# Index loads of the gather ring moved two steps later on SyncE, in all four edge passes

## The edit

The call of `indices` leaves `gather` and becomes a stage of SyncE of its own, with a lag two larger than that of the gather: the load for group g + 5 (g + 8 in the third pass) is issued at step g + 2 of SyncE, not g, in the passes with lag 0, and at g + 6, not g + 4, in the third. Its wait for the rows of group g - 1, its size and its number stay as they were. In its step it stands behind the other loads named ahead of it in the list.

```diff
         def gather(self, g, s_free, s_ahead=None, lead=0):
-            self.indices(g)
             u = g.at(self.slots)
...
-            ps.run([(0, gather), (1, load_queries), (2, queries_to_edges), (5, sums), (6, ps.add(0)), (4, message),
+            ps.run([(0, gather), (1, load_queries), (2, ps.indices), (2, queries_to_edges), (5, sums), (6, ps.add(0)), (4, message),
...
-            ps.run([(0, gather), (0, load_attr), (1, hidden), (3, sums), (2, weighted), (4, ps.add(0)), (4, ps.add(1)),
+            ps.run([(0, gather), (0, load_attr), (2, ps.indices), (1, hidden), (3, sums), (2, weighted), (4, ps.add(0)), (4, ps.add(1)),
...
-            ps.run([(0, load_emb), (4, gather), (1, hidden1), (3, hidden2), (5, weights), (7, sums), (2, silu1), (4, silu2),
+            ps.run([(0, load_emb), (4, gather), (6, ps.indices), (1, hidden1), (3, hidden2), (5, weights), (7, sums), (2, silu1), (4, silu2),
...
-            ps.run([(0, gather), (0, load_far), (1, load_resets),
+            ps.run([(0, gather), (0, load_far), (1, load_resets), (2, ps.indices),
```

## What the kernel has to compute

```python
edge_index = jnp.stack([src, dst])
x = _layernorm(x + L0(x, edge_index, ...))            # Q[dst], K[src], V[src]: exp(clip(dot)) weights
x = _layernorm(x + L1(x, edge_index, edge_attr_64))   # (x[src] + edge_msg) * edge_weight
x = _layernorm(x + L2(x, edge_attr_3, edge_weight))   # tensor product of x[src] with directions
x = _layernorm(x + L3(x, src, dst))                   # softmax over f_src[src] + f_dst[dst], times f_v[src]
```

## The kernel as it stood

| | before |
|---|---|
| time, median of 3 runs | 5845.81 us (5832.2 to 5847.98) |
| profiled execution, time / span | 5826.29 us / 5822.2 us |
| TensorE matmul / VectorE / ScalarE / GpSimd busy, share of the span | 71% / 57% / 48% / 56% |
| first pass, window 143 to 1424 us: TensorE / GpSimd busy, share of DMA | 771.59 us / 731.33 us, 0.64 |
| second pass, 1600 to 2800 us | 845.70 us / 734.34 us, 0.29 |
| third pass, 2950 to 4230 us | 1084.05 us / 765.47 us, 0.18 |
| fourth pass, 4400 to 5722 us | 1028.47 us / 733.45 us, 0.60 |

### Its profile

One profiled execution on the slowest core, in us unless ns is written; L12 is line 12 of the kernel. 1 busy time (PEld: TensorE's weight loads), 2 busy tenths in 40 slices (PEclk: granted clock), 3 DMA queues, 4 the chain that ended last, 5 costly groups with the idle time before them and its releaser, 6 DMA issues. The chain is left out here.

```text
span 5822.2 us, 102400 instructions
## 1 busy us (share of the span) xinstructions
PE 4162.3 (71%) x25659; PEld 3789.0 (65%) x25659; DVE 3303.1 (57%) x7522; ACT 2791.5 (48%) x7180; POOL 3267.7 (56%) x3433
## 2 busy tenths in 40 slices
PE   4656665556367767677778888888867777777776
PEld 4555555556366666666757667777767777777776
DVE  3544554445543333333656666666657777777778
ACT  2555555555431111111445555555536666666666
POOL 4555555554566666666466666565635555555552
PEclk7787777778577777777867887777779999999998
DMA  6666666665332222222121111111136656566653
GB/s 197 186 177 178 181 184 173 176 174 171 79 89 65 66 65 65 66 66 66 31 58 45 45 45 45 44 44 45 44 118 175 174 171 176 172 176 174 174 172 98
DMA packets 645300, 676.46 MB, mean 116 GB/s; under 512 B 126720, under 2 KB 511294, under 8 KB 645054
## 3 DMA queue, kind: packets, MB, share of 16 engines
q0 software_dynamic: 132928, 327.04, 21.4%
q1 hardware_dynamic: 511390, 347.67, 20.7%
q10 hardware_dynamic: 864, 0.39, 0.0%
HBM read 583.98 MB, written 89.08 MB: 116 GB/s over the span
## 5 line engine op out<-in xcount | busy, mean ns | idle before, releaser
L971 DVE TENSOR_TENSOR acc<-acc,banks 128x256 f32 x3120 | 1300.2, 417 | 1820.2 <-remote 1088.2
L878 POOL DMA_INDIRECT e_rows<-fsv_t,e_index x771 | 728.6, 945 | 581.0 <-issue 202.2
L878 POOL DMA_INDIRECT xt<-up_t,e_index x799 | 757.9, 949 | 499.8 <-issue 244.3
L878 POOL DMA_INDIRECT e_rows<-kv_t,e_index x771 | 728.4, 945 | 548.3 <-issue 285.5
L878 POOL DMA_INDIRECT e_rows<-x_t,e_index x771 | 729.8, 947 | 449.2 <-issue 214.3
L941 PE MATMUL banks<-xt,e_rows 128*128 128x128 f32 x3328 | 628.3, 347 | 273.2 <-issue 242.0
L941 PEld LDWEIGHTS banks<-xt,e_rows 128*128 128x128 f32 x3328 | 566.7, 255 | 324.5 <-issue 293.7
L1063 PE MATMUL banks<-e_q_rows,e_sel_t 128*128 128x128 f32 x1664 | 324.0, 356 | 569.1 <-issue 269.2
L1206 ACT ACTIVATE e_rows<-banks,e_rows 128x128 f32<-128x128 f32 x832 | 233.4, 373 | 943.9 <-remote 683.1
L1063 PEld LDWEIGHTS banks<-e_q_rows,e_sel_t 128*128 128x128 f32 x1664 | 280.8, 255 | 606.8 <-issue 470.5
L941 PE MATMUL banks<-xt,e_msg 128*128 128x128 f32 x3328 | 560.5, 326 | 147.3 <-issue 141.6
(11 more groups left out here) (192 smaller groups left out, 7641.6 us busy)
## 6 DMA issues: line engine op xcount, KB each, us to landing
e_q_rows<-q_t SPq DMA_DIRECT2D x832, 64.0 KB
sel_d<-e_sel_t SPq DMA_DIRECT2D x208, 256.0 KB
e_sel_t<-sel_d SPq DMA_DIRECT2D x208, 256.0 KB
e_far<-fdst_t SPq DMA_DIRECT2D x832, 64.0 KB
e_near<-near_d SPq DMA_DIRECT2D x208, 128.0 KB
xt<-in_attr_rows SPq DMA_DIRECT2D x208, 128.0 KB
e_resets<-reset_d SPq DMA_DIRECT2D x208, 128.0 KB
xt<-up_t,e_index POOLq DMA_INDIRECT x799
```

What stands on the lines that cost most here:

```text
L878: G.indirect_dma_start(out=self.rows[0:n, u, i, 0:self.width], out_offset=None, in_=self.table, in_offset=bass.IndirectOffsetOnAxis(ap=ind ...
L971: V.tensor_tensor(to, to, new, ALU.add).then_inc(self.s_added[i], 1)
```

## Expected

It took TensorE to bound the second and third pass, while in the first TensorE waits 181.4 us for query rows. Bunching added 23 us to 5845.8, giving 5869 us; it predicted 5868 us, range 5815 to 5930 us.

## On the chip

The kernel now needs 10.1% more time.

The changed kernel takes 6428.5 us (median of 8 runs, 6408.27 to 6450.2) where the kernel before takes 5836.9 us on the same chip: a ratio of 1.1012, 95% interval 1.0992 to 1.1032. The engines do the same work as before, in a longer span. First the page of the changed kernel: the span, the busy time of each engine, and the gathers of the fourth and the first pass with GpSimd's idle time before them.

A forecast was written before the change was run, and what follows sets the result against it.

The forecast's parts named there:

- What moves: First and fourth pass: GpSimd stands still 13 to 15 us once in every five groups, then issues 20 gathers back to back.
- Rows in time: Gathers' lead falls from about seven groups to four or five, over 25 us; landing and four gathers need some 10 us.
- The term that failed: Bunched gathers in first and fourth pass delay loads feeding TensorE: 0.3 us at each of about 78 index loads, 23 us.
- The way back: Rival: pauses after bunches repay other loads; 5845 us or down to 5820; chances 0.31 within 0.3%, 0.28 faster.

## Afterwards

### Why the prediction was wrong

The main cause of the loss is that GpSimd, held once in every five groups by the later index load, issues its gathers mostly in runs of 16, and that the other engines nearly stop behind the fourth to eighth gather of a run (in the fourth pass VectorE is busy 0.99 of the time of the first four gathers and 0.03 to 0.09 of that of the others). The number that shows it: with the late index load kept and GpSimd let go group by group, the kernel took 1.0028 times the time of the kernel before; with the index load in its old place and GpSimd held once in five groups until TensorE had done the group four earlier, 1.138 times. In the fourth pass of the changed kernel GpSimd spends 579 us on gathers behind the fourth of a run, before 163 us (463 and 130 gathers so placed, times 1.25 us). Over both passes, in the changed kernel and in the four others that were slower than the kernel before, the loss is 0.77 to 0.90 of what this time grew by.

- *What moves.* The prediction had GpSimd wait 13 to 15 us once in five groups in the first and fourth pass, and then issue its gathers back to back. In kind it does: 538.1 us in 37 waits in the fourth pass, 14.5 us each, and 292.1 us in 27 waits in the first, 10.8 us each, shorter than predicted. The 20 gathers come as 16 and, after some 4 us, four more. The second and third pass were to lose nothing; they changed by 9.5 and -1.4 us.
- *Rows in time.* The prediction held that a lead of four or five groups is enough for the rows to land. It is: with every gather in both passes held to a lead of four groups the ratio was 1.0028.
- *The term that failed.* The bunching was priced at 0.3 us for each of about 78 index loads, 23 us in all. It cost 557.5 us in the two passes, 7.1 us for each. The ground given was four destination-row loads that took 7.56 us in a run and 2.04 us ahead of one, read as loads that reach TensorE late. No row bears the 0.3 us: the difference of these two is 5.52 us, and 78 times that is 431 us. The mechanism was also another one: in a run SyncE itself is held up, and TensorE, ScalarE and VectorE nearly stand too. In the first pass TensorE's wait for query rows fell, from 181.4 to 24.4 us, and its idle time without any wait ahead of the same matmuls rose, from 250.0 to 344.2 us. In the fourth pass its matmuls came at a tenth of their rate (4 in 4.8 us against 42 in 5 us). The trace of the kernel before could have shown it: in a run of twelve gathers in its second pass VectorE is busy 3.96 of the first 5 us, then 1.35 of 5 us, then 0.00 of 4.7 us.
- *The way back.* That the pause gives back what the run takes came true in part: VectorE is busy 0.80 of the pauses, before 0.52. But the pauses are some 18 to 21 us in a cycle of 42 to 45 us, and VectorE alone has 23 us of work for five groups (974 us for the 208 groups of the pass). They can't hold it.
- *The clock.* TensorE's granted clock goes from 0.93 to 0.50 in a run after its matmuls have thinned out, and is at 1.00 again only in the pause behind it; half is its lower level, 1.2 GHz. This follows the standstill and adds to it: busy throughout, TensorE did 26 matmuls in 5 us at 0.51, and 47 at 1.00. Over the fourth pass the granted clock is 0.79, before 0.92. How much of the loss it is was not measured.

Two other causes that the runs exclude: the bytes moved (with half of them in the fourth pass VectorE still stood at 0.2 of 5 us, at 52 GB/s), and full DMA engines (as a mean of all 16 a share of 0.36 to 0.41 while the engines stood, 0.20 with half the bytes). Waiting for TensorE does not explain ScalarE and SyncE: in one run an instruction of each started 19 us after the matmuls that it needed had ended. What stays open is why a long run of indirect DMAs holds up these engines; no run here looked below that. Loading of instructions is not seen there: the trace books 118 packets under it in the whole span, and none in the last twelve gathers of that run, in which all 605 packets are the gathers' own.

### What to carry to other kernels

The time at which an off-path engine comes free is not the only thing that matters; the rhythm in which it then issues was worth 10% here. Release indirect gathers by a wait at each group, so that GpSimd issues a few and stands, and look for runs of more than four in the timeline before moving anything that GpSimd waits for. Here such a wait brought the time back to that of the kernel before and no further. The second pass keeps its runs of up to twelve in both kernels, and what breaking them would give was not tried. Ahead of pricing such a bunch by one stretched load, take the busy time of all engines over one bunch that the trace already holds.

### What was not expected of the hardware

Four indirect DMAs one behind the other (5 us) left the other engines at work in the fourth pass: VectorE was busy 4.99 of 5 us. Behind them everything thins out, in the kernel before too. Its second pass has runs of twelve; the windows of one of them (length, busy time and instructions of PE, PEld, DVE, ACT and POOL, granted clock, DMA share, GB/s):

```profile
2207.40:2212.40 5.00, 3.98 (x19) 4.01 (x20) 3.96 (x10) 1.50 (x6) 3.78 (x5) 0.50 0.40 92
2212.40:2217.40 5.00, 4.72 (x37) 4.53 (x36) 1.35 (x3) 0.00 (x0) 3.78 (x5) 0.89 0.23 53
2217.40:2222.10 4.70, 1.12 (x4) 0.61 (x4) 0.00 (x0) 1.14 (x4) 3.76 (x4) 0.81 0.36 84
```

Over that whole pass VectorE's busy share, taken over the 1.25 us from each gather's start, is 0.71, 0.20 and 0.02 in the first, second and third four gathers of a run. SyncE's own instructions are slow there: the one that only sets a register for the destination-row loads has a median of 0.029 us and a longest of 1.418 us in the changed kernel (1.422 us in the kernel before), by the view of that line (minimum, median and maximum in ns):

```profile
L1496 SPq MOVE e_far<-fdst_t x832: 2/29/1418, 4601.3 to 6341.8; - x167
```

Where the long ones lie is plain in the first pass of the changed kernel, by the records of the same instruction for the query rows: 92 of the 140 that start behind the fourth gather of a run take over 0.3 us, and 11 of the 381 that start in a pause.

The Trainium skill, page "SBUF — State Buffer", section "SBUF: two separate sides", states that engine ports and DMA ports do not contend, and that on the engines' side only the port pair that VectorE and GpSimd share does. The traces show a standstill that such a pair does not account for, since TensorE, ScalarE and SyncE stand as well: 4 matmuls and no ScalarE instruction in the 4.8 us in which VectorE has none. The Trainium skill, page "DMA: Bandwidth & Descriptors", section "Issuing engines are not separate DMA queues", states that the transfers of all issuing engines run on the same 16 DMA engines and interleave there. The trace agrees that both kinds move together where both are issued: in the first 5 us of a run SyncE's queue moved 0.63 MB and GpSimd's 0.31 MB. Behind, GpSimd's alone moved, and a mean share of 0.36 to 0.41 leaves no lack of DMA engines to explain the standstill.
